# Token tower: the output bias on VectorE, a new place for the low halves, wide column sums, and beta behind the C product

## The edit

The bout add moves from GpSimd (end of step i) to VectorE (step i+2, just ahead of the residual add). VectorE's low halves of the next chunk (dve_hlo) move from ahead of the residual add to behind the statistics, ahead of inp and the scan; the first step and the one after the last keep the old place. The column sums multiply by 128 columns of ones and not by one, so that 128 equal columns are written for each tile and one of them is read; the second half of them moves from behind the output products to the middle of them. The three small beta products of the next layer, which stood between the Z, B and C products, stand together behind the first C product. ScalarE rounds the weights of the next layer one matrix per step, u and z in steps 2 and 3 of a layer and o in the step after, each ahead of dec.

```diff
--- before.py
+++ after.py
@@ -28,6 +28,7 @@
 MQ = 64
 NG, GT = T // 64, 64
 E1N, S1N, E2N, MN = 8, 16, 4, 4
+SUMW = 128
 NS = E1N * S1N
 KE = E1N * E2N
 NB = 4
@@ -70,7 +71,7 @@
         mhalf = sb("mhalf", [P, 8])
         nb = sb("nb", [P, 2, TPC])
         ident = sb("ident", [P, P])
-        ones = sb("ones", [P, 2])
+        ones = sb("ones", [P, SUMW])
         keep["hhi_at"] = at[0]
         hhi = sb("hhi", [P, 2, H2, CH], F32R)
         keep["hf_at"] = at[0]
@@ -323,17 +324,12 @@
                 pl.wait_ge(s["dv_uclo"], 2 * i + 2)
 
             for i in range(STEPS):
-                c, l, p = i % NC, i // NC, i % 2
                 if i:
                     low_gate(i)
                     low_conv(i)
                 else:
                     low_conv(i)
                     low_gate(i)
-                pl.wait_ge(s["ac_xn"], TPC * (i + 1))
-                pl.wait_ge(s["dw_b"], 16 * (i // NC + 1))
-                xx = X[:, TPC * c:TPC * (c + 1), :]
-                pl.tensor_tensor(xx, xx, bout[:].unsqueeze(1).broadcast_to([P, TPC, D]), ALU.add).then_inc(s["bou"], 1)
             def clamp(a):
 
                 f, e = fg[:, a % 2, :, 1:], eqk[:, a % 2]
@@ -551,12 +547,18 @@
                     ac.wait_ge(s["pe_y"], k + 1)
                     if k >= 1:
                         ac.wait_ge(s["dv_x"], TPC * k)
-                    ac.copy(y[:], MM[3][:, 0:TPC]).then_inc(s["ac_y"], 1)
+                    ac.copy(y[:], MM[3][:, 0:SUMW * TPC:SUMW]).then_inc(s["ac_y"], 1)
                 if i < STEPS:
                     ac.wait_ge(s["dv_conv"], 6 * (i + 1))
                     if i >= 2:
                         ac.wait_ge(s["pe_c"], 2 * (i - 1))
                     ac.copy(uchi[:, p], uc[:, p]).then_inc(s["ac_uchi"], 1)
+                if c == 2 and l + 1 < LAYERS:
+                    act_w(ac, "u", l + 1)
+                if c == 3 and l + 1 < LAYERS:
+                    act_w(ac, "z", l + 1)
+                if c == 0 and 1 <= l < LAYERS:
+                    act_w(ac, "o", l)
                 if i == STEPS + 1:
                     act_exps(ac, 1)
                 if 1 <= i <= STEPS:
@@ -568,11 +570,6 @@
                         r = slice(P - PH[h], P)
                         ac.activation(dec[0:PH[h], h, :, 1:], MM[0 if h else 3][r, :].rearrange("p (b s) -> p b s", b=BPC),
                                       ACT.Sigmoid, bias=pc[r, k // NC, h, BD:BD + 1], scale=-1.0).then_inc(s["ac_dec"], 1)
-                if c == 2 and l + 1 < LAYERS:
-                    act_w(ac, "u", l + 1)
-                    act_w(ac, "z", l + 1)
-                if c == 3 and l + 1 < LAYERS:
-                    act_w(ac, "o", l + 1)
                 if i <= STEPS:
                     act_ln(ac, i + 2)
                 if i == 0:
@@ -798,7 +795,7 @@
                             o = uc[r, p, h, :].rearrange("p (b s) -> p b s", b=BPC)
                             dv.scalar_tensor_tensor(out=o, in0=u[r, p, h, :, k:k + S], scalar=pc[r, l, h, W1 + k - 1:W1 + k],
                                                     in1=o, op0=ALU.mult, op1=ALU.add).then_inc(s["dv_conv"], 1)
-                if i <= STEPS:
+                if i == 0 or i == STEPS:
                     dve_hlo(dv, i + 1)
                 if i == 0:
                     dv.wait_ge(s["pl_f"], 6)
@@ -813,6 +810,10 @@
                 if 2 <= i:
                     k = i - 2
                     kc = k % NC
+                    dv.wait_ge(s["ac_xn"], TPC * (k + 1))
+                    dv.wait_ge(s["dw_b"], 16 * (k // NC + 1))
+                    xx = X[:, TPC * kc:TPC * (kc + 1), :]
+                    dv.tensor_tensor(xx, xx, bout[:].unsqueeze(1).broadcast_to([P, TPC, D]), ALU.add).then_inc(s["bou"], 1)
                     dv.wait_ge(s["ac_y"], k + 1)
                     dv.wait_ge(s["bou"], k + 1)
                     for t in range(TPC):
@@ -822,6 +823,8 @@
                                                 in1=xx, op0=ALU.mult, op1=ALU.add).then_inc(s["dv_x"], 1)
                 if i:
                     dve_ln(dv, i + 2)
+                if 0 < i < STEPS:
+                    dve_hlo(dv, i + 1)
                 if 1 <= i <= STEPS:
                     k = i - 1
                     if k == 0:
@@ -946,7 +949,7 @@
                     def sums(tiles):
                         for t in tiles:
                             for h in range(H2):
-                                r = pe.matmul(MM[3][:, t:t + 1], hc[0:PH[h], k % 2, h, t * P:(t + 1) * P], ones[0:PH[h], 0:1],
+                                r = pe.matmul(MM[3][:, SUMW * t:SUMW * (t + 1)], hc[0:PH[h], k % 2, h, t * P:(t + 1) * P], ones[0:PH[h], :],
                                               start=(h == 0), stop=(h == 1))
                         return r
 
@@ -955,13 +958,14 @@
                     pe.wait_ge(s["dv_sglo"], 2 * (k + 1))
                     pe.wait_ge(s["lo_wo"], k // NC + 1)
                     for t in range(TPC):
+                        if t == 2:
+                            sums((2, 3)).then_inc(s["pe_y"], 1)
                         if k >= 1 and t % 2 == 0:
                             pe.wait_ge(s["dv_x"], TPC * (k - 1) + t + 2)
                         r = five(pe, OP[t // 2][:, (t % 2) * D:(t % 2 + 1) * D], whi["o"][k // NC % 2], wlo["o"][k // NC % 2], slice(0, D),
                                  sghi[:, k % 3], sglo[:, k % 3], slice(t * P, (t + 1) * P), rows=True)
                         if t % 2:
                             r.then_inc(s["pe_o"], 1)
-                    sums((2, 3)).then_inc(s["pe_y"], 1)
                 if i == STEPS + 1:
                     pe_keys(pe, 1)
                 if 1 <= i <= STEPS:
@@ -978,21 +982,19 @@
                     if k >= 1:
                         pe.wait_ge(s["ac_y"], k)
                     beta = c == 2 and l + 1 < LAYERS
+                    five(pe, MM[3][:], *z, ZA, *x).then_inc(s["pe_z"], 1)
+                    if i < STEPS:
+                        pe.wait_ge(s["ac_sig"], 2 * i + 1)
+                    five(pe, MM[1][:], *z, BA, *x).then_inc(s["pe_b"], 1)
+                    if i < STEPS:
+                        pe.wait_ge(s["ac_sig"], 2 * i + 2)
+                    five(pe, MM[2][:], *z, CA, *x).then_inc(s["pe_c"], 1)
                     if beta:
                         pe.wait_ge(s["dw_u"], 16 * (l + 2))
                         pe.wait_ge(s["dv_hlo"], 2 * (i + 2))
-                        pe_beta(pe, l + 1, 0)
-                    five(pe, MM[3][:], *z, ZA, *x).then_inc(s["pe_z"], 1)
-                    if beta:
-                        pe_beta(pe, l + 1, 1)
-                    if i < STEPS:
-                        pe.wait_ge(s["ac_sig"], 2 * i + 1)
-                    five(pe, MM[1][:], *z, BA, *x).then_inc(s["pe_b"], 1)
-                    if beta:
-                        pe_beta(pe, l + 1, 2).then_inc(s["pe_ph"], 1)
-                    if i < STEPS:
-                        pe.wait_ge(s["ac_sig"], 2 * i + 2)
-                    five(pe, MM[2][:], *z, CA, *x).then_inc(s["pe_c"], 1)
+                        for n in range(3):
+                            r = pe_beta(pe, l + 1, n)
+                        r.then_inc(s["pe_ph"], 1)
                     pe.wait_ge(s["ac_dec"], 2 * k + 2)
                     five(pe, MM[3][0:DB, :], *z, CB, *x).then_inc(s["pe_c"], 1)
 
```

## The program it belongs to

```python
x = embedding[tokens] + pos_enc[:S][None]
for l in range(4):
    h = layernorm(x, ln_g[l], ln_b[l])
    uv = h @ Win[l].T + b_in[l];  u, v = uv[..., :D], uv[..., D:]
    uc = dwconv_causal(u, convw[l], convb[l])            # 4 taps
    delta = softplus(uc @ Wd[l].T + bd[l])
    Bm = uc @ WB[l].T + bB[l];  Cm = uc @ WC[l].T + bC[l]
    hs = scan(h = h * exp(-delta) + uc * Bm)             # along the sequence
    y = sum(hs * Cm, axis=-1)[..., None]
    x = x + ((y * sigmoid(v)) @ Wout[l].T + bout[l])
```

## Where the time went without the edit

| | before |
|---|---|
| time, median of 3 | 705.6 us |
| profiled execution, its own time | 703.5 us |
| its span | 701.8 us |
| TensorE busy in the span | 627.6 us (89%) |
| VectorE busy | 449.4 us (64%) |
| ScalarE busy | 373.5 us (53%) |
| GpSimd busy | 287.5 us (41%) |
| bout add on GpSimd, 16 times | 39.6 us, 2476 ns each |
| scan on VectorE, 16 times | 39.1 us, 2446 ns each |

### One profiled run, no edit

How to read it: one execution, slowest core, us unless ns; L and a number is a source line. 1 busy time by engine, 2 the same in 40 slices (tenths; PEclk the granted TensorE clock), 3 DMA queues, 4 the chain that set the end, 5 groups by cost and what they waited for, 6 DMA issues and landing times.

```text
span 701.8 us, 11800 instructions
## 1 busy us (share of the span) xinstructions
PE 627.6 (89%) x4212; PEld 542.8 (77%) x4212; DVE 449.4 (64%) x1067; ACT 373.5 (53%) x944; POOL 287.5 (41%) x286
## 2 busy tenths in 40 slices
PE   1468999999999999898888887988999999999997
PEld 1357877877888788787877787657777899999997
DVE  6698999898899888565866654455666233333334
ACT  1766765866676666256647787454655322222220
POOL 5886677667656666345644221121000011111110
PEclk9979999999999999798999999999999999999999
DMA  6600010002000000000002000254100599999973
GB/s 128 174 0 2 1 63 11 1 2 64 9 2 7 1 0 1 1 1 0 1 1 58 12 1 1 68 136 189 59 2 0 133 306 317 307 309 325 327 245 108
DMA packets 24066, 59.23 MB, mean 84 GB/s; under 512 B 5496, under 2 KB 13040, under 8 KB 24008
## 3 DMA queue, kind: packets, MB, share of 16 engines
q1 hardware_dynamic: 19616, 53.70, 23.9%
q0 software_dynamic: 4128, 4.57, 3.5%
q10 hardware_dynamic: 264, 0.20, 0.1%
HBM read 53.70 MB, written 1.57 MB: 79 GB/s over the span
## 4 chain that ended last, share of the span: by engine, by line
PE 61%; DVE 16%; ACT 9%; issue 6%; POOL 5%; DMA 2%; SPq 0%; ACTq 0%; DVEq 0%; POOLq 0%
PE mm L184 14%; PE mm L1784 8%; PE op L1802 7%; PE op L184 6%; PE mm L1790 5%; PE mm L949 4%; DVE uc L799 4%; ACT xn L395 2%; PE tp L896 2%; PE op L1770 2%; PE op L1772 2%; DVE YN L1530 1%; DVE hs L843 1%; DVE sl2T L1605 1%; PE mm L1698 1%
## 5 line engine op out<-in xcount | busy, mean ns | idle before, releaser
L1396 POOL DMA_DIRECT2D oall<-osb x30 | 20.8, 693 | 181.8 <-DVE osb L1618 181.8
L1626 DVE SCALAR_TENSOR_TENSOR ac<-mm,b1b,gl 128x128 f32<-128x128 f32 x128 | 36.0, 344 | 91.3 <-ACT gl L1493 91.3
L1493 ACT ACTIVATE gl<-mm,b1b 128x128 f32<-128x128 f32 x128 | 36.6, 368 | 97.6 <-PE mm L1790 97.6
L799 DVE SCALAR_TENSOR_TENSOR uc<-u,pc,uc 128x512 f32<-128x512 f32 (+1 forms) x96 | 76.3, 809 | 18.8 <-ACT uc L530 16.6
L184 PE MATMUL mm<-uchi,whi_z 128*128 128x512 f32 (+1 forms) x160 | 66.7, 417 | 3.0 <-ACT dec L569 3.0
L395 ACT ACTIVATE xn<-X,nb,rs 128x192 f32<-128x192 f32 x80 | 37.3, 538 | 58.7 <-POOL nb L268 58.7
L184 PE MATMUL mm<-uchi,wlo_z 128*128 128x512 f32 (+1 forms) x160 | 64.1, 401 | 0.0
L1784 PE MATMUL mm<-sl2T,w1b 128*128 128x128 f32 x512 | 62.5, 275 | 0.0
L1784 PEld LDWEIGHTS mm<-sl2T,w1b 128*128 128x128 f32 x512 | 61.2, 192 | 0.2
L306 POOL TENSOR_TENSOR sglo<-sig,sghi 128x512 fp32r<-128x512 f32 x16 | 24.1, 1508 | 65.8 <-ACT sghi L545 65.7
L1802 PE MATMUL op<-w2b,ac 128*128 128x192 f32 x256 | 50.2, 339 | 0.2 <-DVE ac L1626 0.2
(11 more groups left out here) (287 smaller groups left out, 1705.3 us busy)
## 6 DMA issues: line engine op xcount, KB each, us to landing
w1b<-w SPq DMA_DIRECT2D x32, 768.0 KB, 8.4
w2b<-w SPq DMA_DIRECT2D x32, 384.0 KB, 4.6
wsl<-wsl SPq DMA_DIRECT2D x8, 576.0 KB
b2b<-b SPq DMA_DIRECT2D x32, 96.0 KB, 6.4
oall<-osb POOLq DMA_DIRECT2D x30, 96.0 KB, 7.2
wst_z<-wz SPq DMA_DIRECT2D x4, 576.0 KB, 4.9
wst_u<-wu SPq DMA_DIRECT2D x4, 384.0 KB, 3.7
out<-X SPq DMA_DIRECT2D x8, 192.0 KB, 2.3
```

The lines of the kernel that those rows point to most:

```text
L799: dv.scalar_tensor_tensor(out=o, in0=u[r, p, h, :, k:k + S], scalar=pc[r, l, h, W1 + k - 1:W1 + k], in1=o, op0=ALU.mult, op1=ALU.add).then ...
L1493: ac.activation(gl[:, n % 2, c, :], MM[2 * (n % 2) + 1][:, c * P:(c + 1) * P], ACT.Gelu_apprx_tanh, bias=b1b[:, k, HID // P + c:HID // P + ...
L1626: dv.scalar_tensor_tensor(out=ac2[:, n % 2, c, :], in0=MM[2 * (n % 2)][:, c * P:(c + 1) * P], scalar=b1b[:, k, c:c + 1], in1=gl[:, n % 2, ...
```

## Expected

No single engine was taken as the bound, but a loop through the layer norm, with VectorE limiting next. A gain of 0.5 us per step times 16 steps, 8 us, gave 697.5 us, range 689 to 704.

## Timing with the edit

The edit cost 1.2% of the run time.

The changed kernel took 713.5 us (median of 4 runs, 711.73 to 714.67) against 704.9 us before: the ratio is 1.0123, with a 95% interval of 1.0091 to 1.0155. It is slower by 1.2%, where 697.5 us and a gain had been forecast. The profiled execution took 713.74 us, with a span of 712.0 us.

The account below looks back on a forecast made before the run.

Parts of the forecast that it names:

- The wait for nb, and its 1.9 us: Layer-norm loop: with low halves behind the statistics, nb can finish before the scan, up to 1.9 us less on that way.
- Bout at 0.95 us: On the way from convolution to statistics: the bout add on VectorE costs an estimated 0.95 us.
- The idle time of VectorE as the room for a gain: Tower step: VectorE idles 1.7 us; minus 0.95 for bout leaves 0.75 at most, of which 0.5 is taken.
- Wide sums as neutral: TensorE's column sums: 128 columns cost nothing extra, as the weights are loaded anyway.
- The clock, which the forecast left out of the sum: Behind the last step: an escape of the low clock would add to the gain; no size was counted.
- The way to the other side that was named: Full VectorE: later hlo delays the next u products and TensorE, 0.2 us per step, 709 us; slower by over 1%: 0.07.

## Review

### Why the prediction was wrong

**The main cause.** The change fills both of the engines that were nearly full. With the bout add back on GpSimd, and all else as changed, the kernel took 707.5 us and not 713.5: beside wide sums, bout on VectorE is 6.0 us of the loss. The remaining 3.5 us over the 704.0 us of before are the balance of two parts: sums of 128 columns alone made the old kernel 8.6 us slower (712.6 us), and the new order gave 5.1 us back (712.6 to 707.5). How the parts act together shows in the length of four steps of the tower at the full clock, from scan to scan (us):

| order | sums, columns | bout on | four steps |
|---|---|---|---|
| old (the kernel before) | 1 | GpSimd | 64.8 |
| old | 1 | VectorE | 66.95 to 67.0 |
| old | 128 | GpSimd | 66.85 |
| new | 1 | GpSimd | 64.9 |
| new | 1 | VectorE | 65.0 |
| new | 128 | GpSimd | 65.0 |
| new (the changed kernel) | 128 | VectorE | 66.6 to 67.9 |

In the old order each cost is seen alone, some 2 us in four steps. The new order hides either of them, but not both together, and it never goes below the 64.8 us of before. The row of the new order with narrow sums and bout on VectorE rests on one group of four steps; another group, of which the first follows a low clock, takes 65.5 us. The new order stands here for all the other moves at once: the low halves, the place of the second sums, beta and ScalarE's weights. Only the low halves were moved alone.

**The wait for nb, and its 1.9 us: right in size, but not worth a shorter step.** The forecast was that nb, placed ahead of the scan, would no longer last as long as the scan. It went from 2.15 us to 0.20 us, and ScalarE's wait for it from 3.19 to 1.28 us in the step compared. With both costs undone nb takes 0.20 us as well, and four steps still take 64.9 us. What holds them there was not found; no single wait stands out, and both engines have more to do than before (VectorE 61.3 us and not 58.2, TensorE 63.2 and not 62.4).

**Bout at 0.95 us: right in size.** It took 0.94 us.

**The idle time of VectorE as the room for a gain: the step that failed first.** The forecast took 1.7 us of idle time per step, subtracted 0.95 for bout and counted on 0.5 of the remaining 0.75 us. It took VectorE's other work to be constant. It is not: the mean scan from 85 to 285 us went from 2.42 to 2.91 us, since GpSimd's low half of uc, which used to queue behind the held-back nb until the scan was over, now starts just ahead of the scan. The six instructions of the convolution took 5.01 us and not 4.70 on average. 0.94 + 0.49 + 0.31 is 1.74 us, as much as all of the idle time there was. VectorE was then busy 198.8 of 208 us, and a step took 16.8 us and not 16.2. A full VectorE is still not the whole cause: with narrow sums it was as full (62.7 of 65.0 us), and four steps took 65.0 us against 64.8 before.

In these traces a GpSimd instruction and the scan take turns rather than share. GpSimd's low half ended 0.83 us behind the scan's start and the scan took 0.69 us longer; in another step it was 1.22 us and 1.07 us. The other way round, an nb that started 0.15 us behind the scan ended with it. The Trainium skill says this in "SBUF — State Buffer", section "Who interferes with whom": a VectorE instruction with two SBUF inputs contends with a GpSimd instruction that reads SBUF, and issue order decides who blocks. The traces agree. So the 2 us of nb were not only a loss: while nb waited, the low half behind it stayed off the scan, which took 2.30 us.

**Wide sums as neutral: the second step that failed.** The reason given was that the weights are loaded anyway. In the chain of waits eight instructions took 1.05 to 1.07 us with one column and 1.47 to 1.49 us with 128, twice per step: 0.84 us more, on an engine that had 7.4 us idle in 208 us, or 0.6 us per step. That alone leaves no room for a gain, and the forecast looked only at VectorE's idle time. Alone the wide sums cost 8.6 us. In the new order with bout on GpSimd they filled TensorE to 207.9 of 208 us, and with bout on VectorE they made four steps 66.6 to 67.9 us and not 65.0. How much of an instruction hides behind the next weight load was not separated.

**The clock, which the forecast left out of the sum.** Sums of one column put back into the changed kernel did not make it faster as a whole (715.5 us against 713.5): the mean clock fell to between 0.949 and 0.966, from 0.981 to 0.983, and four steps at a mean of 0.90 took 69.8 us where four at the full clock took 65.0. With both the sums and bout put back it was 709.9 us, at 0.954 to 0.969, against 707.5 us at 0.976 to 0.981 with bout alone put back. So in the new order the kernels with sums of 128 columns ran at the higher clock, and the two sides come out about even. That the columns are the cause is not shown, and two readings speak against it as the only one. In the old order the clock was the same with either sums (0.971 to 0.985 with one column, 0.971 to 0.983 with 128). Two kernels have the same idle time at the tower's start, 4.3 of 12 us from 50 to 62 us in the changed one, and 4.0 us in the old one with only bout moved; the first kept the full clock there, and the second went to 0.50 and stayed there or near it for some 25 us. But another run of the second kernel had a mean of 0.983, as high as any of the first. No run varied the number of columns between 1 and 128.

**The way to the other side that was named** (VectorE full, the later low halves hold back the next u products, its delay handed to TensorE, 709 us) happened in part. VectorE was full, and from 85 to 285 us the only wait listed for TensorE's products is one ahead of the u products, 3.5 us in three places, for VectorE's inp, which stands behind the low halves:

```profile
L185 PE MATMUL mm<-hhi,whi_u 128*128 128x512 f32 x72 | 30.0, 417 | 4.0 <-DVE inp L837 3.5
```

But it cost 0.6 us per step and not 0.2, and without the wide sums, which it did not name, four steps took 65.0 us and not 66.6 to 67.9. Its chance had been put at 0.07.

### What to carry to other kernels

An idle share of an engine is room only if its other instructions keep their length: before work is added to a VectorE that is 90% busy, look which GpSimd instruction a freed wait will set loose, and what of VectorE it will then overlap. When two engines are both near full, two small costs can each nearly vanish alone and be seen only together (here 2 us in four steps), so try them in pairs. A gain in order pays only until the fuller engine has no idle time, so price a "free" widening on that engine in the chain of waits, and not by lengths in which neighbours overlap. When the clock moves between two kernels, compare steps at the same granted clock before the whole times. A wait that must move with another (here beta's for the low halves) makes half of a change much worse than all of it.

### What the runs showed that was not expected

- TensorE's clock can fall to 0.50 while the profile shows no idle time. From 146 to 154 us of the kernel with both costs undone TensorE is busy all the time, and the granted clock goes from 0.95 to 0.50, behind and amid products of one column. One layer later the same products pass at the full clock. The Trainium skill ties the clock to how busy the engine has been ("TensorE: Matmul & The Clock Gate", section "What's actually happening"); in this trace the clock fell with the profile's busy time at 4.00 of 4 us.
- A GpSimd add of 128x768 that starts while a scan runs lasts 3.7 us. In a step of the kernel before in which it starts 1.4 us after the scan has ended (at 59.77 us) it lasts 1.8 us. In the kernel with bout back it started 0.60 us behind the scan (138.32 and 137.72) and took 3.73 us, ending 1.65 us behind the scan's end.
- Moving two VectorE instructions of 0.7 us behind the residual add and the statistics, and nothing else, cost 24.8 us (728.6 against 703.9). Most of it fits one wait in each of three layers: four steps around one took 72.6 us and not 64.8.
